# Summing the two halves of a rotary embedding in TensorE's accumulator instead of on VectorE

## The chip, the cores and the metric

The kernel runs on one core of a Trainium2 chip. The time is the device time of one execution in microseconds (us), the median of several runs. The core has a matrix engine (TensorE, PE in the rows, with its weight loads shown apart as PEld), three elementwise engines (VectorE is DVE, ScalarE is ACT, GpSimd is POOL) and a queue for transfers (SyncE, SP). Each engine works through its own list of instructions in order, and semaphores make one wait for another.

## The reference, cut to what matters

One layer of a transformer on x of shape (8, 512, 128): a layer norm, causal attention with 16 heads of size 8, a residual, a second layer norm, and a routed spline network with a last layer norm and residual. What the change touches is the rotation of the queries and keys:

```python
qkv = x @ w_qkv.T                        # per head: q, k, v of size 8
q = _rms_norm(q, q_norm_w)
k = _rms_norm(k, k_norm_w)
q_out = concatenate([q1 * cos - q2 * sin, q2 * cos + q1 * sin], axis=-1)
k_out = concatenate([k1 * cos - k2 * sin, k2 * cos + k1 * sin], axis=-1)
attn = softmax(where(causal, -inf, einsum('bhqd,bhkd->bhqk', q, k) * scale))
```

A rotated head is a cosine part (each element times its own cosine) plus a sine part (the other half of the head times the signed sine). All data are float32.

## The kernel before, in words

The kernel is written engine by engine, with waits on semaphores by hand. The work goes over eight batches of 512 tokens, that is four tiles (t) of 128 tokens by 128 features. A body of twenty steps (s = 0 to 19) handles batch b: attention of b in four groups of four heads (five score blocks each), the preparation of batch b + 2 (norm, projection, head norm, rotation, splitting into bf16 parts), and the end of batch b - 1 (output projection, second norm, router). Body 0 begins at about 51 us of the span; the rotations of batches 2 to 7 lie in bodies 0 to 5. Batches 0 and 1 are prepared ahead of the bodies, in a prologue.

The rotation of batch i goes through four engines. VectorE writes the normed heads into zn (line 960) and the cosine part into qkr (`rotate_cos`, line 969). GpSimd writes the sine part into sq (`rotate_sin`, line 1376, two instructions). VectorE adds the two in place (`rotate_sum`, line 974), in step 15 of the body, just ahead of `choose_cluster` (lines 1086 to 1110), which picks the router's cluster of batch b - 1 and needs the values that GpSimd computes in `lines` (lines 1409, 1413, 1416). TensorE transposes the queries in step 17 and the keys in step 19 (`qk_transposed`, line 370, four tiles each). Both go into the same PSUM bank psA in bodies 0 to 5, so the second transposition waits until VectorE has read the first. VectorE's `split` (lines 983, 985, 987; steps 18 and 19) reads the bank into bf16 parts; its second instruction, line 985, is the last to read the bank. Line 974's tile sq is also where `head_sums` (line 942) puts the squares for the norm of the next batch.

A transposition is a product with the identity with TensorE's transpose flag set; the tile is the stationary operand and the identity is moving:

```python
ins = nc.tensor.transpose(dst[:, t * P:(t + 1) * P], s, ident)
```

The order is fixed by the code. Bodies 0, 1 and 5 to 7 are written out on every engine; bodies 2 to 4 are a hardware loop (`over_batches`, line 256), with registers for the batch number. The bodies exist twice, behind a branch on a flag that is read at run time (`either`, line 265): one form for large weights, which doesn't run here, and the plain form. TensorE reads the flag after the transpositions of batch 1.

Of the kernel before, what the change touches and what calls it, by code (L numbers as in the profile page):

```python
# [36 lines left out]
ALU = mybir.AluOpType  # L37
# [3 lines left out]
P = 128  # L41
B, T, D = 8, 512, 128
# [72 lines left out]
def build(nc, x_d, wqkv_d, wproj_d, sig_d, cw1_d, tab_d, vec_d, const_d, out_d):  # L115
    with ExitStack() as ctx:
# [6 lines left out]
        def sem(name):  # L123
# [87 lines left out]
        (const_in, w_in, x0_in, x1_in, xr_in, out_done, scr_done,  # L211
         wsc_ready, rope_ready, zeros_ready,
         stat1, mv1, ln1, r01, nw1, xn_ready, t1_done, xnT_done, z_done, z_copied, sq_done,
         ss_done, lnq, rq0, nwq, rq_done, zn_done, rope_a, rope_b, qkr_done,
         kt_done, p1_done, rest_done, p2_done, parts_done,
         s_ready, exp_done, masks_ready, v_moved, v_ready, pv_done, o_copied, ot_done, rec_done, on_done,
         op_done, onT_done, pr_done, x1_done,
# [5 lines left out]
            "const_in w_in x0_in x1_in xr_in out_done scr_done "  # L223
            "wsc_ready rope_ready zeros_ready "
            "stat1 mv1 ln1 r01 nw1 xn_ready t1_done xnT_done z_done z_copied sq_done "
            "ss_done lnq rq0 nwq rq_done zn_done rope_a rope_b qkr_done "
            "kt_done p1_done rest_done p2_done parts_done "
            "s_ready exp_done masks_ready v_moved v_ready pv_done o_copied ot_done rec_done on_done "
            "op_done onT_done pr_done x1_done "
# [25 lines left out]

        def over_batches(eng, body):

            for b in range(2):
                body(b)
            with eng.Fori(2, B - 3) as b:  # L260
                body(b)
            for b in range(B - 3, B):
                body(b)

        def either(eng, main):
# [16 lines left out]
        def later(i, n):  # L282

            return i >= n if isinstance(i, int) else True
# [82 lines left out]
        def _(pe):  # L367
# [22 lines left out]

            def qk_transposed(i, qk):
                if qk == 0:
                    pe.wait_ge(qkr_done, i + 1)
                    if later(i, 1):
                        pe.wait_ge(z_copied, (i + 1) * TT)
                    if later(i, 4):
                        pe.wait_ge(got_copied, 2 * i - 6)
                elif later(i, 2):
                    pe.wait_ge(rest_done, 2 * i + 1)
                transposes(heads_bank(i, qk), [qkr[:, t, qk, :] for t in range(TT)]).then_inc(kt_done, 1)  # L400

            def maxima(b, j):

# [409 lines left out]
        def _(dve):  # L813
# [122 lines left out]
            def head_sums(i, a):  # L936

                ts = slice(2 * a, 2 * a + 2)
                dve.wait_ge(z_copied, i * TT + (2 * a + 2))
                if later(i, 1):  # L940
                    dve.wait_ge(ss_done, 2 * i + (a - 1))
                ncv.tensor_tensor(sq[:, ts, :], zqk[:, ts, :], zqk[:, ts, :], ALU.mult).then_inc(sq_done, 1)  # L942
                dve.wait_ge(sq_done, 2 * i + (a + 1))
                if later(i, 1):
                    dve.wait_ge(nwq, 3 * i)
                n = 2 * 2 * H
                ncv.tensor_reduce(rr[:, 0, a * n:(a + 1) * n], sq[:, ts, :].rearrange("p t (g d) -> p (t g) d", d=HD),
                                  axis=AX.X, op=ALU.add).then_inc(ss_done, 1)

            def head_norm(i):  # L950
                dve.wait_ge(rq0, i + 1)
                if later(i, 1):
                    dve.wait_ge(zn_done, i)
                refine(rr[:, 0, :], 1.0 / HD, EPS_RMS, rr[:, 1, :], rr, nwq, i)

                dve.wait_ge(nwq, 3 * i + 3)
                if later(i, 1):
                    dve.wait_ge(rope_b, i)
                    dve.wait_ge(qkr_done, i)
                ncv.tensor_tensor(zn[:, :, :].rearrange("p t (g d) -> p (t g) d", d=HD),  # L960
                                  zqk[:, :, :].rearrange("p t (g d) -> p (t g) d", d=HD),
                                  rr[:, 4, :].unsqueeze(2).broadcast_to([P, TT * 2 * H, HD]), ALU.mult)\
                   .then_inc(zn_done, 1)

            def rotate_cos(i):
# [1 line left out]
                if later(i, 1):  # L967
                    dve.wait_ge(kt_done, 2 * i)
                ncv.tensor_tensor(q4, z4, cw.broadcast_to([P, 2 * TT, H, HD]), ALU.mult).then_inc(rope_a, 1)

            def rotate_sum(i):
                dve.wait_ge(rope_a, i + 1)
                dve.wait_ge(rope_b, i + 1)
                ncv.tensor_tensor(q4, q4, b4, ALU.add).then_inc(qkr_done, 1)  # L974

            def split(i, qk):

# [241 lines left out]
            def body(b, exact):  # L1219
                k = place(b)  # L1220
                for s in range(NQ * SLOTS):
# [41 lines left out]
                    if s == 15:  # L1263
                        normalise(b, 1)
                        if k >= 1:
                            gates_start(b - 1, 0)
                        copy_quad(b, 2)
                        if k < B - 2:
                            rotate_sum(b + 2)
                    if s == 16 and 1 <= k < B - 1:  # L1270
                        choose_cluster(b - 1)
                    if s == 18:
# [55 lines left out]
            head_norm(0)  # L1328
            rotate_cos(0)
            copy_norm(1)  # L1330
            rotate_sum(0)
            split(0, 0)
            split(0, 1)
            prepare_masks()
# [2 lines left out]
            head_norm(1)  # L1337
            rotate_cos(1)
            norm1_stats(2)
            rotate_sum(1)  # L1340
            split(1, 0)
            split(1, 1)
            norm1(2)
# [13 lines left out]
        def _(pool):  # L1357
# [11 lines left out]
            def rotate_sin(i):  # L1369

                pool.wait_ge(zn_done, i + 1)
                if later(i, 1):
                    pool.wait_ge(qkr_done, i)
                half = HD // 2
                for a, c in ((0, half), (half, 0)):
                    ins = ncg.tensor_tensor(b4[:, :, :, a:a + half], z4[:, :, :, c:c + half],  # L1376
                                            sw[:, :, :, a:a + half].broadcast_to([P, 2 * TT, H, half]), ALU.mult)
                ins.then_inc(rope_b, 1)
# [218 lines left out]
```

## Time and profile before

| what | value |
|---|---|
| median of 3 runs | 415.98 us (415.01, 415.98, 417.72) |
| the profiled execution's own time | 417.87 us |
| its span, first to last instruction | 415.6 us |
| mean granted TensorE clock | 0.837 of full speed |
| busy: TensorE, VectorE, ScalarE, GpSimd | 279.1, 333.3, 225.7, 162.2 us |

The span and all durations come from the one profiled execution. An engine's busy share is a mean over a prologue (to about 51 us), six bodies that prepare a later batch (to about 275 us) and a tail. The granted clock has two levels, 1.2 and 2.4 GHz, shown as 0.50 and 1.00; a value between them is a mean over a stretch that holds both.

### The profile page before, as it was taken

The page shows a single profiled execution, that of the slowest core. Times are in us where ns is not written, and L with a number is a line of the kernel's source. Part 1 is how long each engine was busy: PE and PEld are TensorE (multiplying, and loading weights), DVE is VectorE, ACT ScalarE, POOL GpSimd, SP SyncE. Part 2 cuts the span into 40 slices and gives each one's busy share as a digit, 9 for nine tenths or more (in the row PEclk, how much of TensorE's full clock was granted, in tenths as well). Part 3 has the DMA queues.
Part 4 walks back from the last instruction along what each step waited for, and adds up shares of the span by engine and source line. Part 5 has one row for each costly group of instructions (what it writes and reads, how often), then busy time and mean ns, then how long its engine had stood idle before and what let it go on. Part 6 is the DMA issues. An engine that isn't in the chain of part 4 may idle for free.

```text
span 415.6 us, 7543 instructions
## 1 busy us (share of the span) xinstructions
PE 279.1 (67%) x2416; PEld 129.6 (31%) x2416; DVE 333.3 (80%) x957; ACT 225.7 (54%) x353; POOL 162.2 (39%) x166
## 2 busy tenths in 40 slices
PE   0631289789769987998798799957978684060010
PEld 0230123244334443444344344523433243040010
DVE  4778753865989789898988977889469878989987
ACT  1302078848755875686487568765796582014000
POOL 8123410330345143316505341657125342734640
PEclk9958559989997998999999889989898995555555
DMA  7205451224205211511431061142110000000311
GB/s 203 74 1 192 120 187 43 74 93 138 60 18 182 85 41 35 193 38 38 151 96 55 3 225 40 39 151 77 40 39 2 0 2 1 0 0 2 101 51 50
DMA packets 33826, 30.57 MB, mean 74 GB/s; under 512 B 3456, under 2 KB 31744, under 8 KB 33792
## 3 DMA queue, kind: packets, MB, share of 16 engines
q1 hardware_dynamic: 33792, 30.15, 23.4%
q8 instruction: 17, 0.28, 0.3%
q14 instruction: 17, 0.14, 0.1%
HBM read 15.46 MB, written 14.68 MB: 73 GB/s over the span
## 4 chain that ended last, share of the span: by engine, by line
DVE 44%; PE 29%; issue 13%; ACT 6%; POOL 5%; DMA 1%; DVEq 0%; SPq 0%; ACTq 0%; POOLq 0%
PE psO L468 8%; PE psS L437 5%; PE psA L388 4%; PE psC L370 4%; ACT pt L664 3%; PE psA L370 3%; DVE qkr L974 2%; DVE cell L1089 2%; POOL sq L1376 2%; DVE cell L1092 2%; DVE step L1086 2%; DVE sq L942 2%; PE psC L488 2%; DVE zn L960 2%; DVE oT L1023 2%
## 5 line engine op out<-in xcount | busy, mean ns | idle before, releaser
L664 ACT ACTIVATE pt<-psS 128x1024 f32<-128x1024 f32 x160 | 160.9, 1023 | 67.0 <-PE psS L451 66.0
L468 PE MATMUL psO<-pt,vaug 128*32 128x512 f32 (+3 forms) x1024 | 101.7, 472 | 0.0
L437 PE MATMUL psS<-stq,stk 51*128 51x256 bf16 (+3 forms) x512 | 69.7, 320 | 10.2 <-ACT pt L664 7.1
L451 PE MATMUL psS<-sooner_b,later_b 64*128 64x256 bf16 (+1 forms) x320 | 45.8, 264 | 0.0
L437 PEld LDWEIGHTS psS<-stq,stk 51*128 51x128 bf16 x512 | 21.0, 96 | 64.9 <-issue 39.7
L1376 POOL TENSOR_TENSOR sq<-zn,swt 128x512 f32<-128x512 f32 x16 | 24.9, 1574 | 41.5 <-DVE zn L960 41.5
L1384 POOL TENSOR_TENSOR parts<-rest,parts 128x512 bf16<-128x512 f32 x16 | 18.5, 1158 | 49.7 <-DVE parts L987 49.7
L370 PE MATMUL psC<-const,oT 128*128 128x128 f32 x128 | 21.8, 297 | 14.8 <-DVE sc L1065 5.8
L370 PE MATMUL psA<-const,qkr 128*128 128x128 f32 x52 | 10.5, 336 | 30.6 <-DVE qkr L974 16.8
L1429 POOL TENSOR_TENSOR xf<-xf,const 128x512 f32<-128x512 f32 (+1 forms) x8 | 8.4, 1055 | 57.5 <-DVE xf L1056 57.5
L468 PEld LDWEIGHTS psO<-pt,vaug 128*32 128x32 f32 x1024 | 20.7, 110 | 27.4 <-issue 27.3
L1393 POOL TENSOR_TENSOR vaug<-vtok,const 128x128 f32<-128x128 f32 x32 | 15.2, 477 | 33.2 <-PE psO L468 33.2
L1023 DVE COPY oT<-psO 128x512 f32<-128x512 f32 x32 | 21.8, 683 | 6.7 <-PE psO L468 6.2
L388 PE MATMUL psA<-wqkv,xnT 128*128 128x384 f32 x52 | 24.8, 561 | 0.8 <-DVE xnT L934 0.8
L370 PEld LDWEIGHTS psC<-const,oT 128*128 128x128 f32 x128 | 16.0, 153 | 24.1 <-DVE oT L1023 12.5
L942 DVE TENSOR_TENSOR sq<-zqk 128x512 f32<-128x512 f32 x16 | 14.1, 878 | 7.8 <-ACT vtok L657 7.8
L656 ACT ACTIVATE zqk<-psA 128x256 f32<-128x256 f32 x26 | 10.1, 388 | 17.1 <-PE psA L388 17.0
L451 PEld LDWEIGHTS psS<-sooner_b,later_b 64*128 64x128 bf16 x320 | 17.4, 99 | 5.7 <-issue 1.5
L1409 POOL TENSOR_TENSOR line<-u,const 128x224 f32<-128x224 f32 x16 | 9.5, 594 | 23.5 <-DVE u L1078 22.6
L370 PEld LDWEIGHTS psA<-const,qkr 128*128 128x128 f32 x52 | 6.7, 165 | 35.5 <-DVE qkr L974 18.8
L370 PE MATMUL psA<-const,hot 128*128 128x128 f32 x16 | 4.0, 338 | 19.7 <-DVE hot L1120 19.7
L527 PE MATMUL psA<-tab,hotT 64*128 64x193 f32 x60 | 15.7, 388 | 1.5 <-ACT hotT L689 0.9
(172 smaller groups left out, 581.3 us busy)
## 6 DMA issues: line engine op xcount, KB each, us to landing
stacks<-parts SPq DMA_DIRECT2D x16, 384.0 KB, 2.6
stq<-stacks SPq DMA_DIRECT2D x64, 96.0 KB, 2.2
stk<-stacks SPq DMA_DIRECT2D x64, 96.0 KB, 2.3
stacks<-parts SPq DMA_DIRECT2D x16, 256.0 KB, 2.8
xs<-x SPq DMA_DIRECT2D x8, 256.0 KB, 4.4
stacks<-parts SPq DMA_DIRECT2D x16, 128.0 KB, 2.6
out<-xs SPq DMA_DIRECT2D x8, 256.0 KB, 2.4
wqkv<-w_qkv_t SPq DMA_DIRECT2D x1, 192.0 KB, 4.2
```

What stands on the lines that cost most here:

```text
L370: ins = nc.tensor.transpose(dst[:, t * P:(t + 1) * P], s, ident)
L388: nc.tensor.matmul(projection_bank(i, t)[:, 0:3 * D], xnT[:, t * P:(t + 1) * P], wqkv[:, :], start=True, stop=True).then_inc(z_done, 1)
L437: nc.tensor.matmul(bank[:, at:at + T - kb * P], stk[64 * hh:64 * hh + SROWS, j, gg, kb * P:(kb + 1) * P], stq[64 * hh:64 * hh + SROWS, j, ...
L451: ins = nc.tensor.matmul(out, later_b[rows, :], sooner_b[rows, :].unsqueeze(1).broadcast_to([64] + shape), start=False, stop=True)
L468: ins = nc.tensor.matmul(psO[32 * c:32 * c + VW, j % 2, kb * P:T], vaug[:, kb, 4 * j + c, :], pt[:, j % 2, u * SW + off:u * SW + off + T - ...
L527: ins = nc.tensor.matmul(bank[:, u * 256:u * 256 + TABW], hotT[half, u * P:(u + 1) * P], tab[half, :], start=True, stop=True)
L664: nc.scalar.activation(pt[:, j % 2, s * SW:(s + 1) * SW], psS[:, (j * SLOTS + s) % 2, :], ACT.Exp).then_inc(exp_done, 1)
L942: ncv.tensor_tensor(sq[:, ts, :], zqk[:, ts, :], zqk[:, ts, :], ALU.mult).then_inc(sq_done, 1)
L1023: ncv.tensor_copy(oT[:, j % 2, :], psO[:, j % 2, :]).then_inc(o_copied, 1)
L1376: ins = ncg.tensor_tensor(b4[:, :, :, a:a + half], z4[:, :, :, c:c + half], sw[:, :, :, a:a + half].broadcast_to([P, 2 * TT, H, half]), AL ...
L1384: ncg.tensor_tensor(parts[:, qk, 2, :], rest[:, qk, :], parts[:, qk, 1, :], ALU.subtract)\
L1393: ncg.tensor_tensor(vaug[:, :, 4 * j:4 * j + 4, 0:HD], v, one.unsqueeze(1).broadcast_to([P, TT, 4, HD]), ALU.mult)\
```

## The change: what it does, and its diff

`rotate_sum` goes. TensorE multiplies the cosine part of a tile with the identity and opens an accumulation in PSUM, and then multiplies the sine part with the identity and closes it; the bank holds the transposed sum. These are plain float32 products without the transpose flag, eight for each call of `qk_transposed` where there were four transpositions. The semaphore of the sum goes with it: TensorE waits for the cosine part (`rope_a`) and the sine part (`rope_b`) themselves, and what waited for the sum before it overwrote sq or zn now waits for the transposition or for the parts. The hardware loop goes too: all eight bodies are written out.

```diff
@@ over_batches
-            for b in range(2):
-                body(b)
-            with eng.Fori(2, B - 3) as b:
-                body(b)
-            for b in range(B - 3, B):
+            for b in range(B):
                 body(b)
@@ TensorE, qk_transposed(i, qk)
                 if qk == 0:
-                    pe.wait_ge(qkr_done, i + 1)
+                    pe.wait_ge(rope_a, i + 1)
+                    pe.wait_ge(rope_b, i + 1)
...
-                transposes(heads_bank(i, qk), [qkr[:, t, qk, :] for t in range(TT)]).then_inc(kt_done, 1)
+                bank = heads_bank(i, qk)
+                for t in range(TT):
+                    nc.tensor.matmul(bank[:, t * P:(t + 1) * P], qkr[:, t, qk, :], ident, start=True, stop=False)
+                    ins = nc.tensor.matmul(bank[:, t * P:(t + 1) * P], sq[:, t, qk * D:(qk + 1) * D], ident,
+                                           start=False, stop=True)
+                ins.then_inc(kt_done, 1)
@@ VectorE, head_sums(i, a)
                 if later(i, 1):
                     dve.wait_ge(ss_done, 2 * i + (a - 1))
+                    dve.wait_ge(kt_done, 2 * i)
@@ VectorE, head_norm(i)
                 if later(i, 1):
+                    dve.wait_ge(rope_a, i)
                     dve.wait_ge(rope_b, i)
-                    dve.wait_ge(qkr_done, i)
@@ VectorE
-            def rotate_sum(i):
-                dve.wait_ge(rope_a, i + 1)
-                dve.wait_ge(rope_b, i + 1)
-                ncv.tensor_tensor(q4, q4, b4, ALU.add).then_inc(qkr_done, 1)
@@ VectorE, body, s == 15
                         copy_quad(b, 2)
-                        if k < B - 2:
-                            rotate_sum(b + 2)
@@ VectorE, prologue
-            rotate_sum(0)
...
-            rotate_sum(1)
@@ GpSimd, rotate_sin(i)
                 if later(i, 1):
-                    pool.wait_ge(qkr_done, i)
+                    pool.wait_ge(kt_done, 2 * i)
```

VectorE's list at step 15 of a body before (oT is a copy of the attention's output, L974 the sum, L1086 to L1092 the begin of `choose_cluster`):

```order
L1078 TENSOR_SCALAR u<-gate 128x32
L1023 COPY oT<-psO 128x512
L974 TENSOR_TENSOR qkr<-qkr,sq 128x1024
L1086 TENSOR_TENSOR step<-u,const 128x256
L1089 TENSOR_TENSOR cell<-step 128x224
L1092 TENSOR_TENSOR cell<-cell,line 128x224
```

In the changed kernel L974 is gone from this place and the step of L1086 follows the copy at once; the lines after it stay in their order.

TensorE's list from step 17 to step 19 of a body before (L370 on qkr are the transpositions of queries and keys, L437 and L451 the scores, L468 the product with the values):

```order
L370 MATMUL psA<-const,qkr 128x128 x4
L370 MATMUL psC<-const,oT 128x128 x4
L437 MATMUL psS<-stq,stk 128x512 x2
L451 MATMUL psS<-sooner_b,later_b 128x128 x2
L468 MATMUL psO<-pt,vaug 32x384 x4
L437 MATMUL psS<-stq,stk 128x384 x2
L437 MATMUL psS<-stq,stk 128x128 x2
L451 MATMUL psS<-sooner_b,later_b 128x2x128 x2
L468 MATMUL psO<-pt,vaug 32x128 x4
```

The same place in the changed kernel, from the last of the four pairs of the queries to the first of the four pairs of the keys:

```order
L399 MATMUL psA<-const,qkr 128x128
L400 MATMUL psA<-const,sq 128x128
L366 MATMUL psC<-const,oT 128x128 x4
L439 MATMUL psS<-stq,stk 128x512 x2
L453 MATMUL psS<-sooner_b,later_b 128x128 x2
L470 MATMUL psO<-pt,vaug 32x384 x4
L439 MATMUL psS<-stq,stk 128x384 x2
L439 MATMUL psS<-stq,stk 128x128 x2
L453 MATMUL psS<-sooner_b,later_b 128x2x128 x2
L470 MATMUL psO<-pt,vaug 32x128 x4
L399 MATMUL psA<-const,qkr 128x128
L400 MATMUL psA<-const,sq 128x128
```

Where four transpositions stood there are now four pairs of products; nothing else changes its place.

## Rows read from the trace of the kernel before

**Rows 1.** Windows, one sum to the next: length; busy PE, PEld, DVE, ACT, POOL; clock; DMA
```profile
192.50:229.00 36.50, 31.48 (x310) 14.63 (x302) 33.41 (x96) 25.94 (x43) 14.47 (x18) 1.00 0.27 86
```

**Rows 2.** Timeline, VectorE in body 3: start, duration, line, operation, tiles, shapes
```profile
192.53 1.22 DVE L974 TENSOR_TENSOR qkr<-qkr,sq 128x1024 f32<-128x1024 f32 x1
193.67 0.84 DVE L1086 TENSOR_TENSOR step<-u,const 128x256 f32<-128x256 f32 x1
195.28 0.39 DVE L1092 TENSOR_TENSOR cell<-cell,line 128x224 f32<-128x224 f32 x1
198.94 0.69 DVE L985 TENSOR_TENSOR rest<-psA,parts 128x512 f32<-128x512 f32 x1
200.50 0.68 DVE L983 CAST parts<-psA 128x512 bf16<-128x512 f32 x1
```

**Rows 3.** Timeline, TensorE in body 3 (in brackets idle before, and its releaser)
```profile
193.93 0.66 PE L370 MATMUL psA<-const,qkr 128*128 128x128 f32 x4
196.55 0.43 PE L468 MATMUL psO<-pt,vaug 128*32 128x128 f32 x8
199.69 0.66 PE L370 MATMUL psA<-const,qkr 128*128 128x128 f32 x4 [2.71 <-DVE rest L985]
200.28 0.39 PE L437 MATMUL psS<-stq,stk 51*128 51x512 bf16 x2
203.86 0.39 PE L437 MATMUL psS<-stq,stk 51*128 51x256 bf16 x4
```

**Rows 4.** Timeline, TensorE, four plain float32 products (eight records), clock high, then low
```profile
135.67 1.16 PE L488 MATMUL psC<-wproj,turned 128*128 128x128 f32 x8
136.76 0.39 PE L437 MATMUL psS<-stq,stk 51*128 51x384 bf16 x4
...
349.62 2.08 PE L488 MATMUL psC<-wproj,turned 128*128 128x128 f32 x8 [0.69 <-ACT turned L669]
```

**Rows 5.** Timeline, GpSimd in body 3, `lines` beside the sum, then without it
```profile
192.74 1.49 POOL L1413 TENSOR_TENSOR line<-line,dk 128x224 f32<-128x224 f32 x1
194.31 0.68 POOL L1416 TENSOR_TENSOR line<-line,vec 128x224 f32<-128x224 f32 x1
...
205.85 0.63 POOL L1413 TENSOR_TENSOR line<-line,dk 128x224 f32<-128x224 f32 x1
```

**Rows 6.** Timeline, TensorE in bodies 1, 2 and 4 from the second transposition on
```profile
124.22 1.12 PE L370 MATMUL psA<-const,qkr 128*128 128x128 f32 x4 [2.84 <-DVE rest L985]
130.12 0.39 PE L437 MATMUL psS<-stq,stk 51*128 51x256 bf16 x4
...
162.42 0.66 PE L370 MATMUL psA<-const,qkr 128*128 128x128 f32 x4 [2.71 <-DVE rest L985]
167.38 0.39 PE L437 MATMUL psS<-stq,stk 51*128 51x256 bf16 x4
...
236.15 1.12 PE L370 MATMUL psA<-const,qkr 128*128 128x128 f32 x4 [2.71 <-DVE rest L985]
242.25 0.49 PE L437 MATMUL psS<-stq,stk 51*128 51x256 bf16 x4
```

**Rows 7.** Timeline, VectorE, the residual's wait for TensorE in bodies 2 to 5
```profile
136.99 0.69 DVE L1040 TENSOR_TENSOR xs<-psC,xs 128x512 f32 x1 [1.58 <-PE psC L488]
174.25 0.69 DVE L1040 TENSOR_TENSOR xs<-psC,xs 128x512 f32 x1 [0.94 <-PE psC L488]
210.72 0.69 DVE L1040 TENSOR_TENSOR xs<-psC,xs 128x512 f32 x1 [0.20 <-PE psC L488]
249.10 0.69 DVE L1040 TENSOR_TENSOR xs<-psC,xs 128x512 f32<-128x512 f32 x1 [1.69 <-PE psC L488]
```

**Rows 8.** Timeline, TensorE in the prologue and at the first scores
```profile
28.15 1.97 PE L370 MATMUL psS<-const,qkr 128*128 128x128 f32 x8 [5.65 <-DVE qkr L974]
46.53 1.11 PE L370 MATMUL psA<-const,qkr 128*128 128x128 f32 x4 [13.40 <-DVE qkr L974]
51.38 0.61 PE L437 MATMUL psS<-stq,stk 51*128 51x512 bf16 x2 [2.88 <-issue]
```

More of the change, by code:

```diff
@@ L213, in build @@
          stat1, mv1, ln1, r01, nw1, xn_ready, t1_done, xnT_done, z_done, z_copied, sq_done,
-         ss_done, lnq, rq0, nwq, rq_done, zn_done, rope_a, rope_b, qkr_done,
+         ss_done, lnq, rq0, nwq, rq_done, zn_done, rope_a, rope_b,
          kt_done, p1_done, rest_done, p2_done, parts_done,
@@ L225, in build @@
             "stat1 mv1 ln1 r01 nw1 xn_ready t1_done xnT_done z_done z_copied sq_done "
-            "ss_done lnq rq0 nwq rq_done zn_done rope_a rope_b qkr_done "
+            "ss_done lnq rq0 nwq rq_done zn_done rope_a rope_b "
             "kt_done p1_done rest_done p2_done parts_done "
```

## The prediction

> **What bounds the kernel now.** I read the windows first, then the timelines of the two engines that pass the rotated heads to each other. A body is 36.5 us from one sum to the next, and in body 3 VectorE is busy for 33.4 of that and TensorE for 31.5, with ScalarE at 25.9 [rows 1]. Neither of the first two is idle for long, and the chain of waits hops between them: the sum (L974, 1.22 us) lies on VectorE ahead of `choose_cluster`, then comes the read of the queries' bank (ends at 198.94 + 0.69 = 199.63) [rows 2], and TensorE, which finished step 19's work at 196.55 + 0.43 = 196.98, has stood idle 2.71 us for exactly that read before it transposes the keys [rows 3]. VectorE takes up the keys at 200.50 [rows 2] and is then nearly without a pause to the next sum: in body 4 it waits 0.20 us for the residual [rows 7]. So in a body with TensorE at its high clock, VectorE's list sets the length, and what TensorE does before the keys is hidden in a gap.
>
> The clock makes the bodies differ. After a gap of 2.71 to 2.84 us the granted clock falls to its low level in bodies 1, 2 and 4 but not in body 3. From the keys' transposition to the scores of the next body's step 1 it is 5.90, 4.96 and 6.10 us in bodies 1, 2 and 4 [rows 6], against 203.86 - 199.69 = 4.17 in body 3, of which 0.62 is a wait for VectorE's copy (estimate: from the x4 rows in between; without it 3.55) [rows 3]. The low clock costs 2.35, 1.4 and 2.55 us there. VectorE feels it as longer waits for the residual one body later: 1.58, 0.94 and 1.69 us in bodies 2, 3 and 5 [rows 7].
>
> **The change part by part.**
>
> *The sum goes.* The next instruction started 193.67 - 192.53 = 1.14 us after the sum did [rows 2]; that is the most that `choose_cluster` can start earlier in a body. It meets GpSimd's `lines` at L1092. Beside the sum L1413 took 1.49 us, elsewhere 0.63 [rows 5]. If it takes 0.63 without the sum, the values are there at 192.74 + 0.63 + 0.08 + 0.68 = 194.13, and VectorE wants them at 195.28 - 1.14 = 194.14. I leave 0.1 for that and take 1.05 us: the queries' bank is read by 198.58 instead of 199.63.
>
> *Eight products for four transpositions.* Four plain float32 products of this shape keep TensorE for 136.76 - 135.67 = 1.09 us at the high clock and 2.08 at the low [rows 4]; eight are 2.18 or 4.16. Four transpositions hold it for 200.28 - 199.69 = 0.59 [rows 3]. So each call adds 1.59 us, twelve calls in six bodies. The queries' call has its cover: TensorE finishes step 19 at 196.98 + 1.59 = 198.57, when the bank is read (198.58). Without the 2.71 us gap it would cost all its 1.59. The keys' call has no cover on TensorE's side: it runs from 198.6 to about 200.85, 0.07 us of drain included (0.66 against 0.59 before), and VectorE, which took the keys at 200.50, now waits until 200.9 or so, 0.4 to 0.45 us later than before. What is queued behind that wait is all the rest of VectorE's body. The nearest rows bound the price of eight products from both sides: 1.2 us (twice four transpositions) and 4.16 (low clock). I take 2.18 since L488 is the same shape with the same loads and no flag.
>
> Here a rule speaks against the change. The Trainium skill, "Perfetto Trace Analysis", section Transposes, asks that a logical transposition use the transpose and not a standard product. The rows agree on the price, 0.59 against 1.09 us for four tiles [rows 3, 4]; by the rule alone all of the added time would be lost, which is the third rival below.
>
> *The gap closes, and the clock with it.* With 1.59 us more work before the gap and 1.05 us less wait after it, 2.71 becomes about 0 in bodies 2 to 4 and at most about 0.7 in body 1. None of the rows shows the clock falling without a gap of 2.7 us or more. So I count the low stretches of bodies 1, 2 and 4 as gone, up to the wait of VectorE that they cause.
>
> *The prologue.* Two pairs of calls stand in it without cover, and the clock is low there: eight transpositions took 1.97 us at 28.15, and the first scores take 0.61 where 0.39 stands in body 3 [rows 3, 8]. Each pair is sixteen products, 4.4 us high or 8.3 low, and begins 1.2 us earlier since the sum is not waited for. The first pair ends 1.1 to 5 us later than before, the second adds about the same, but VectorE reads the queries meanwhile, TensorE can read the flag behind the last products (2.88 us of idle before the first scores [rows 8]), and a clock that rises during the pairs gives back up to about 2 us that the first body loses now (estimate, from the 1.4 to 2.55 above). Ends: 0 and +6. I take +1.0, near the lower end, because three of the four effects push that way.
>
> *The moved waits.* `rope_b` is done before TensorE comes to the queries in bodies 1 to 5; in body 0 TensorE gains the sum's 1.2 us and pays 1.59. `head_sums` and GpSimd's `rotate_sin` now wait for the transposition of the batch before, which is a quarter of a body or more in the past: 0, and if that cover were gone, one keys' call (2.2 us) per body. The loop's end is 0: body 3 lies inside the loop and shows no pause on either engine that isn't a wait named here [rows 1 to 3]; were each turn of the loop to hide half a us, taking it away would give 1.5.
>
> The sum, body by body:
> - prologue +1.0;
> - body 0 to 1: +0.5, the keys' call as in body 3;
> - body 1 to 2: the residual's wait of 1.58 goes, the keys end 0.1 later (124.22 - 1.05 + 2.25 = 125.4 against 125.3, which was at the low clock): -1.5;
> - body 2 to 3: the wait of 0.94 goes, +0.45: -0.5;
> - body 3 to 4: nothing to regain: +0.45;
> - body 4 to 5: VectorE has less to do in body 5, so between the wait of 1.69 and the whole 2.55 comes back, less 0.1: -2.0;
> - body 5 into the tail: +0.3, between body 1's 0.1 and body 3's 0.45.
>
> Together -1.75 us. The profiled execution's 417.87 becomes 416.1. That execution is 1.9 us above the median of the runs, so on the median of 415.98 the forecast is **414.2 us**. A measurement of this kernel can tell about 1%, 4.2 us, from no change.
>
> **The rivals.**
>
> *The values of `lines` become the wait (slower).* VectorE's first steps of `choose_cluster` take two SBUF inputs as the sum did, and they will now lie where the sum lay beside L1413. If L1413 still takes 1.49 us, the values come at 194.99 as before, VectorE waits at L1092 for 0.85, and only about 0.2 of the sum's time is won. The keys' call then starts 0.9 us later in each of bodies 1 to 5: +4.5, so 418.7 us. It decides when L1413 takes more than about 0.7 us. For: 1.49 beside the sum. Against: 0.63 in the other call of `lines`, which also meets L1086 and L1089 on VectorE [rows 5]. The Trainium skill, "SBUF — State Buffer", section Who interferes with whom, says that such an instruction and a GpSimd one that reads SBUF exclude each other for a whole instruction; by that rule L1413 waits for one short step of 0.6 to 0.8 us, which would put the time between this rival and the forecast. With the prologue at its upper end it is 423. Chance 0.25.
>
> *The products are cheap (faster).* If eight pass in about 1.2 us, as two sets of transpositions do, the keys end 0.55 us earlier than before in a body instead of 0.45 later: -1.0 in bodies 0, 2, 3 and 5, and with the prologue at 0 and all of 2.55 back it is -1.75 - 4.0 - 1.0 - 0.55 = -7.3, 408.7; about 410 with one of these missing. For: weight loads overlap. Against: L488 shows eight records for four such products. Chance 0.2.
>
> *All added products land on the chain.* TensorE would then be the bound: 16 calls x 1.59 - 8 sums x 1.14 = +16.3, 432 us. For: the rule on transpositions. Against: the gap of 2.71 us [rows 3] takes the queries' call. Chance 0.05.
>
> *It does nothing:* what the sum gives, the keys take, and the low clock stays random: 416. Chance 0.05.
>
> **How the numbers follow.** The forecast has 0.45, and the two rivals beside it 0.25 and 0.2. The range of 409.5 to 420.5 reaches to most of the cheap case and to the `lines` case with a middling prologue; the upper end of both, the 432, and the lowest cheap case are left out. Faster by over 1% is below 411.8: most of the cheap case and a little of the forecast, 0.19. Slower by over 1% is above 420.1: the 432, the worse part of the `lines` case, 0.17. Within 1%: 0.64.
>
> **What would show it.** In the profile of the changed kernel: L1413's successor at 0.63 or 1.49; sixteen records per call in 2.2 us; the idle time ahead of the keys' call under 1 us, and the granted clock at 1.00 through bodies 1 to 5; VectorE idle about 1.5 us before it reads the keys; the sum-to-sum period replaced by 36.5 to 37 us in each of bodies 1 to 4; the first scores at 51 to 54 us. The forecast fails if the clock still falls in the bodies, if the prologue comes out several us longer, or if VectorE's wait at L1092 is back.

## The result: 1.3% slower, and outside the range

| | before | changed |
|---|---|---|
| median of 4 runs each, same chip | 416.08 us | 421.37 us |
| lowest, highest | 415.01, 417.72 | 420.20, 422.18 |
| ratio, 95% interval | | 1.0126 (1.0096 to 1.0155) |
| span of the profiled execution | 415.6 us | 420.4 us |

I had forecast 414.2 us, with 409.5 to 420.5 as the range. The measured median lies 0.9 us above the range and 7.2 above the forecast. In what follows a ratio compares undisturbed runs alone, while a median is over all runs of a kernel; where the two disagree, the ratio counts, and a difference "by the ratio" is its share of 416 us.

**The profile after.** From the page: busy time and share of the span of two engines (with their instructions), and the granted clock in 40 slices.

```profile
PE 298.1 (71%) x2608; PEld 152.0 (36%) x2608; DVE 318.7 (76%) x949; ACT 225.3 (54%) x353; POOL 157.7 (38%) x166
PEclk9957668999999997999999699999898996555555
```

Where the 4.8 us of span went shows when one operation is followed through both traces. `zn`, the head norm on VectorE, starts 4.86 us later in body 0 (82.89 against 78.03), and the last head copy of all 4.79 us later (350.09 against 345.30). So the loss is made before body 0 and the bodies come out even (with what writing out the loop gives there, below). Windows from one `zn` to the next, bodies 0 to 4 (length; busy PE, PEld, DVE, ACT, POOL; clock; DMA), before:

```profile
78.03:111.36 33.33, 29.54 (x276) 12.71 (x274) 22.74 (x67) 22.92 (x36) 9.43 (x10) 0.95 0.30 96
111.36:149.56 38.20, 32.48 (x302) 14.54 (x294) 33.64 (x95) 25.09 (x40) 14.56 (x17) 0.91 0.27 84
149.56:186.82 37.26, 32.86 (x306) 15.37 (x302) 33.42 (x94) 25.91 (x42) 14.45 (x17) 0.95 0.27 85
186.82:223.29 36.47, 31.44 (x306) 14.63 (x302) 33.37 (x94) 25.91 (x42) 14.44 (x17) 1.00 0.27 86
223.29:259.82 36.53, 32.50 (x291) 15.23 (x287) 29.70 (x77) 24.48 (x38) 14.44 (x17) 0.91 0.28 87
```

and after:

```profile
82.89:116.06 33.17, 30.78 (x300) 15.13 (x298) 21.39 (x66) 22.90 (x36) 9.42 (x10) 1.00 0.31 97
116.06:152.24 36.18, 32.78 (x326) 16.17 (x318) 30.93 (x94) 24.90 (x40) 13.56 (x17) 1.00 0.28 88
152.24:191.13 38.89, 37.18 (x330) 18.46 (x326) 31.13 (x94) 25.92 (x42) 13.56 (x17) 0.91 0.27 82
191.13:227.26 36.13, 34.15 (x330) 17.46 (x326) 30.88 (x93) 25.69 (x42) 13.56 (x17) 1.00 0.28 88
227.26:264.53 37.27, 35.68 (x315) 17.82 (x311) 27.98 (x77) 24.59 (x38) 13.64 (x17) 0.91 0.28 86
```

VectorE's busy time fell by 2.5 us in body 3 (33.37 to 30.88) and the body by 0.34. Only 1.22 of it is the sum: 0.42 is L1086, which took 0.84 us beside it [rows 2], and 0.88 is an operation that was longer in the loop (see the experiments). TensorE's busy time rose by 2.7. A body is long where the clock column is low, and that moved from bodies 1, 2 and 4 to bodies 2 and 4.

Body 3 of the changed kernel on VectorE (what answers to [rows 2]):

```profile
196.82 0.42 DVE L1084 TENSOR_TENSOR step<-u,const 128x256 f32<-128x256 f32 x1
198.55 0.39 DVE L1090 TENSOR_TENSOR cell<-cell,line 128x224 f32<-128x224 f32 x1 [0.58 <-POOL line L1410]
202.22 0.69 DVE L983 TENSOR_TENSOR rest<-psA,parts 128x512 f32<-128x512 f32 x1
205.05 0.69 DVE L981 CAST parts<-psA 128x512 bf16<-128x512 f32 x1 [1.19 <-PE psA L400]
```

on GpSimd (for [rows 5]):

```profile
196.38 0.57 POOL L1403 TENSOR_TENSOR line<-u,const 128x224 f32<-128x224 f32 x1
197.03 0.68 POOL L1407 TENSOR_TENSOR line<-line,dk 128x224 f32<-128x224 f32 x1
197.79 0.65 POOL L1410 TENSOR_TENSOR line<-line,vec 128x224 f32<-128x224 f32 x1
```

and on TensorE (for [rows 3]; the keys' first products, and what follows their last):

```profile
202.96 0.49 PE L399 MATMUL psA<-const,qkr 128*128 128x128 f32 x2 [0.28 <-DVE rest L983]
...
204.95 0.39 PE L439 MATMUL psS<-stq,stk 51*128 51x512 bf16 x2
```

VectorE has two new waits: 0.58 us for the lines (and 0.59 in their second call of the body, at 211.83) and 1.19 us for the keys. TensorE's gap of 2.71 us [rows 3] is down to 0.28. Eight products keep TensorE for 204.95 - 202.96 = 1.99 us; I had 2.18.

TensorE in the prologue (for [rows 8]):

```profile
45.75 0.77 PE L399 MATMUL psA<-const,qkr 128*128 128x128 f32 x2 [11.61 <-POOL sq L1370]
...
51.16 0.39 PE L400 MATMUL psC<-const,sq 128*128 128x128 f32 x2
53.69 0.39 PE L439 MATMUL psS<-stq,stk 51*128 51x512 bf16 x2 [2.14 <-issue]
...
55.26 0.28 PE L439 MATMUL psS<-stq,stk 51*128 51x256 bf16 x2 [0.79 <-ACT pt L666]
57.86 0.39 PE L439 MATMUL psS<-stq,stk 51*128 51x256 bf16 x2 [2.32 <-issue]
...
59.59 0.61 PE L439 MATMUL psS<-stq,stk 51*128 51x384 bf16 x4 [0.59 <-ACT pt L666]
```

The second pair of groups begins 0.78 us earlier than before and ends about 3 us later. Then comes what no row of before has: in the middle of the first scores TensorE stands still for 2.32 us and waits for nothing that the profile names ("issue").

### The profile page after: what moved, and what is told of

The parts are those of the page before. It is cut to its first block, busy times and chain, and to the rows that moved or that the text cites. A ratio compares the mean times of both kernels' runs of the same rounds, so it can differ in the third digit from the quotient of the medians.

```text
span 420.4 us, 7306 instructions
## 1 busy us (share of the span) xinstructions
PE 298.1 (71%) x2608; PEld 152.0 (36%) x2608; DVE 318.7 (76%) x949; ACT 225.3 (54%) x353; POOL 157.7 (38%) x166
## 4 chain that ended last, share of the span: by engine, by line
PE 39%; DVE 39%; ACT 8%; issue 7%; POOL 5%; DMA 1%; DVEq 0%; SPq 0%; POOLq 0%; ACTq 0%
PE psO L470 10%; PE psS L439 6%; PE psA L384 4%; ACT pt L666 4%; PE psC L366 4%; PE psA L399 3%; PE psA L400 2%; DVE oT L1021 2%; PE psC L490 2%; PE psS L453 2%; DVE zn L963 2%; DVE cell L1090 2%; DVE rest L983 2%; DVE sq L945 2%; DVE parts L981 2%
## 5 line engine op out<-in xcount | busy, mean ns | idle before, releaser
L470 PE MATMUL psO<-pt,vaug 128*32 128x512 f32 (+3 forms) x1024 | 100.4, 467 | 0.0
L399 PE MATMUL psA<-const,qkr 128*128 128x128 f32 x104 | 22.7, 301 | 14.8 <-POOL sq L1370 11.6
L1423 POOL TENSOR_TENSOR xf<-xf,const 128x512 f32<-128x512 f32 x8 | 8.4, 1054 | 56.6 <-DVE xf L1054 56.6
L981 DVE CAST parts<-psA 128x512 bf16<-128x512 f32 x13 | 9.0, 689 | 20.6 <-PE psA L400 20.6
L399 PEld LDWEIGHTS psA<-const,qkr 128*128 128x128 f32 x104 | 16.9, 204 | 20.1 <-issue 17.6
L366 PEld LDWEIGHTS psC<-const,oT 128*128 128x128 f32 x128 | 14.8, 146 | 25.7 <-DVE oT L1021 14.2
L400 PE MATMUL psA<-const,sq 128*128 128x128 f32 x104 | 21.1, 286 | 0.0
L945 DVE TENSOR_TENSOR sq<-zqk 128x512 f32<-128x512 f32 x16 | 13.0, 814 | 7.8 <-ACT vtok L659 7.8
L529 PE MATMUL psA<-tab,hotT 64*128 64x193 f32 x60 | 17.2, 417 | 1.5 <-ACT hotT L691 0.9
```

The lines of the kernel that those rows point to most:

```text
L399: nc.tensor.matmul(bank[:, t * P:(t + 1) * P], qkr[:, t, qk, :], ident, start=True, stop=False)
L400: ins = nc.tensor.matmul(bank[:, t * P:(t + 1) * P], sq[:, t, qk * D:(qk + 1) * D], ident, start=False, stop=True)
L470: ins = nc.tensor.matmul(psO[32 * c:32 * c + VW, j % 2, kb * P:T], vaug[:, kb, 4 * j + c, :], pt[:, j % 2, u * SW + off:u * SW + off + T - ...
```

## The experiments

The edit of each is against the changed kernel unless another is named. "Before" is measured beside each on the same chip and is 415.6 to 415.9 us. e13 to e15 ran on another chip than e1 to e12, so across the two groups only ratios are compared.

| kernel | median us | ratio to before (95%) |
|---|---|---|
| e1 products, loop kept | 419.23 | 1.0085 (1.0055 to 1.0115) |
| e2 no products, loop written out | 412.25 | 0.9944 (0.9910 to 0.9977) |
| e3 products from batch 2 on | 413.81 | 0.9961 (0.9936 to 0.9986) |
| e4 e3 with the loop kept | 415.30 | 0.9995 (0.9970 to 1.0021) |
| e5 changed, plain form first | 417.62 | 1.0046 (1.0021 to 1.0070) |
| e6 e2, plain form first | 411.02 | 0.9893 (0.9860 to 0.9925) |
| e7 e3, lines in two operations | 412.62 | 0.9918 (0.9885 to 0.9950) |
| e8 e3, queries alone by products | 414.98 | 0.9866 (0.9797 to 0.9936) |
| e9 e6, tail in the arm | 409.60 | 0.9883 (0.9845 to 0.9921) |
| e12 e9 frame, products from batch 2 on | 412.75 | 0.9930 (0.9897 to 0.9962) |
| e15 e9 frame, products everywhere | 416.16 | 1.0008 (0.9992 to 1.0025) |
| e13 e9, two-step lines | 405.64 | 0.9760 (0.9724 to 0.9796) |
| e14 e12, two-step lines | 407.81 | 0.9796 (0.9757 to 0.9835) |
| e10 e9 frame, queries by products | 406.89 | 0.9731 (0.9675 to 0.9787) |
| e11 e10, two-step lines | **400.49** | 0.9652 (0.9608 to 0.9695) |

### The two halves of the diff apart (e1 to e4)

The change does two things: the products, and bodies 2 to 4 written out instead of looped over.

```diff
-            for b in range(B):            # e1, e4; e2 makes the opposite edit in the kernel before
+            for b in range(2):
+                body(b)
+            with eng.Fori(2, B - 3) as b:
+                body(b)
+            for b in range(B - 3, B):
```

```diff
             def qk_transposed(i, qk):     # e3, e4; rotate_sum(0) and rotate_sum(1) stand again on VectorE
+                summed = isinstance(i, int) and i < 2
...
+                if summed:
+                    transposes(bank, [qkr[:, t, qk, :] for t in range(TT)]).then_inc(kt_done, 1)
+                    return
```

e1: 

> The accumulating products as in the change, but bodies 2 to 4 stay in the hardware loop. Theory U (written-out program): the changed kernel lost 4.9 us before its first head copy, of which the 2.32 us pause of PE in the middle of the first scores, and some of the low clock after it, come from the longer program; without it about 418 us (before 416.1, changed 421.4). Theory P (uncovered products): all of the loss is the second pair of product groups in the prologue, 45.75 to about 51.5 us in place of 46.53 to 48.5; then it stays at 421 us, and the pause is still there.

e2: 

> The kernel before with nothing changed but the loop written out: sum on VectorE, transposes on TensorE. Theory U: the pause shows in the first scores here too, and the time is about 419 us. Theory P: no pause, 416 us, equal to before within 1 us.

e3: 

> The changed kernel, but batches 0 and 1 (the two of the prologue) are summed on VectorE and transposed, as before. Theory U: the pause stays or moves, since the program is still written out; about 418 to 419 us. Theory P: the prologue's loss of 4.9 us goes and the bodies come out even as in the changed kernel's trace, so 416 to 417 us.

e4: 

> Both: the loop kept, the sum on VectorE for batches 0 and 1, the products for batches 2 to 7. Theories U and P together: the prologue is that of the kernel before, and what the bodies give shows alone: 416 us if they come out even as in the changed kernel's trace (1 to 2: -2.0, 2 to 3: +1.6, 4 to 5: +0.7), 413 us if their loss there was only the place of the low-clock stretches, as my prediction's terms for the bodies (-2.75) had it.

Measured: 419.23, 412.25, 413.81, 415.30 us. Writing out the loop alone is **faster** by 0.6%, 2.3 us by the ratio (the medians lie 3.4 apart), which neither theory had. e1 lies between its two forecasts, e3 below both of its, and e4 at the 416 us of bodies that come out even. The pause is in none of e2 to e4, and e1 has 0.16 us of it, so theory U as I put it (any longer program pauses) is wrong, and so is P's half sentence that the pause stays in e1. By the ratios the products of the first two batches cost 3.7 us with the loop (e1 against e4) and 6.9 without it (the changed kernel against e3); only the second holds the pause. The products of the other six batches cost -0.2 us (e4 against before, an interval that spans zero) and +0.7 (e3 against e2, intervals that overlap): no gain in either that can be told from noise.

A turn of the loop has a price in the traces of e3 and e4, from `zn` to `zn` in body 2, with the clock at 1.00:

```profile
146.86:183.00 36.14, 34.15 (x330) 17.46 (x326) 30.89 (x93) 25.72 (x42) 13.56 (x17) 1.00 0.28 88
```

```profile
148.02:184.77 36.75, 34.23 (x330) 17.47 (x326) 31.84 (x93) 25.79 (x42) 13.51 (x17) 1.00 0.27 86
```

The first is e3, written out; the second, e4, is 0.61 us longer. Three turns at that make 1.8 of the 2.3 us. VectorE is busy 0.95 us longer in e4 with the same 93 operations, and one of them accounts for 0.87 of it: `u`, the small operation that `lines` waits for. In e4 it starts just behind GpSimd's `vtok` and lasts as long as that one, in e3 just ahead of it:

```profile
165.50 1.04 POOL L1414 TENSOR_TENSOR vtok<-vtok,const 128x512 f32<-128x512 f32 x1
165.53 1.05 DVE L1092 TENSOR_SCALAR u<-gate 128x32 f32<-128x32 f32 x1
...
164.35 0.18 DVE L1088 TENSOR_SCALAR u<-gate 128x32 f32<-128x32 f32 x1
164.40 1.04 POOL L1410 TENSOR_TENSOR vtok<-vtok,const 128x512 f32<-128x512 f32 x1
```

It is so in all nine turns of the three kernels with the loop (before, e1, e4: 0.02 or 0.03 us behind, 1.05 or 1.06 us long), and in no body of e2, e3 or the changed kernel (0.04 or 0.05 us ahead, 0.18 us long). So the loop's price shows in these rows as a collision of two engines, and not as a pause at the end of a turn. No run tested this alone, and why the order of the two turns round in the loop no row says.

### The pause (e5, e6, e8)

```diff
-            with eng.If(far > 0):
-                main(True)
-            with eng.Else():
+            with eng.If(far < 1):
                 main(False)
+            with eng.Else():
+                main(True)
```

e5: 

> The changed kernel, but the plain form is the arm that follows the branch, and the exact form (which doesn't run) the one that is jumped to. Theory U (PE waits for code after its jump): the 2.32 us pause of PE in the first scores goes, and some of the 2.14 us ahead of them; with the low clock that follows the pause 2.9 us less than 421.4, so 418 to 419 us. Rival D (the pause is a wait for data of the first stacks): the pause stays where it is and the time is 421 us.

e6 (the same edit in e2): 

> The kernel before with the loop written out (412.3 us measured) and the plain form as the arm that follows the branch. Theory U: the 2.6 us ahead of the first scores gets shorter by about 1 us, 411 us, unless the jump that now stands behind the loop costs as much. Rival D: 412 us.

Measured: 417.62 and 411.02 us; by the ratios that is 3.3 and 2.1 us less. In e5 TensorE goes from the last product into the first scores without any idle time, and there is no pause after:

```profile
53.83 0.39 PE L400 MATMUL psC<-const,sq 128*128 128x128 f32 x2
54.15 0.39 PE L439 MATMUL psS<-stq,stk 51*128 51x512 bf16 x2
```

The stacks' data are the same in both, so rival D falls. That the pause belongs to the jump and to where the code behind it lies was shown once more by chance. In e8 (its edit is in the next part) the same jump lands elsewhere, and the pause sits inside the first pair of scores, 2.91 us, and comes on top of the 2.70 ahead of them:

```profile
51.14 0.61 PE L447 MATMUL psS<-stq,stk 51*128 51x512 bf16 x1 [2.70 <-issue]
54.66 0.58 PE L447 MATMUL psS<-stq,stk 51*128 51x512 bf16 x1 [2.91 <-issue]
```

In the changed kernel's stretch 53.7 to 57.9 us the DMA view has one packet of the instruction queue. The stretch 51.4 to 58 of the kernel before has one as well, without a pause. So that TensorE waits for code fits all runs (the pause stands at another place in another program, most have none, and it goes with the jump), but which fetch is late, no row names.

### The bodies: lines or keys (e7, e8)

```diff
             def lines(i, r):               # e7, operands in short; dc[:, 1] = knot - j * dk, once, on VectorE
-                ncg.tensor_tensor(line, u7, j, ALU.subtract)
-                ncg.tensor_tensor(line, line, dk, ALU.mult)
-                ncg.tensor_tensor(line, line, knot, ALU.add)
+                ncg.tensor_tensor(line, u7, dk, ALU.mult)
+                ncg.tensor_tensor(line, line, dc[:, 1], ALU.add)
```

```diff
+                summed = (isinstance(i, int) and i < 2) or qk == 1      # e8
...
+                    ncv.tensor_tensor(qkr[:, :, 1, :], qkr[:, :, 1, :], sq[:, :, D:2 * D], ALU.add)\
+                       .then_inc(qkr_done, 1)                           # in rotate_sum, for i >= 2
```

e7: 

> The changed kernel with batches 0 and 1 summed as before (413.8 us measured), and the lines on POOL in two operations in place of three, with the constant part worked out once. Theory L (with the sum gone VectorE stands still for the lines, 0.58 us twice in each of six bodies, and this is what ate the sum's 1.22 us): the wait goes and the time falls by 4 to 6 us, 408 to 410 us. Theory K (the keys' products, of 1.2 us at least ahead of VectorE's copy, end last in any case): the wait moves to the keys, and the time is 412 to 414 us.

e8: 

> The same kernel of 413.8 us, but in the bodies only the queries are summed by products; the keys' half is summed on VectorE (an operation of 0.69 us by its size) and transposed. Theory K: VectorE's wait for the keys (1.2 to 2.0 us each body in the changed kernel) goes, and the half sum fills part of the wait for the lines; 0.5 to 1 us a body less, 408 to 411 us. Theory L: the half sum costs what the wait for the lines had hidden, 413 to 415 us.

Measured: 412.62 us, and 414.98 us of which the pause is part. e7 won 1.8 us by the ratio and lies in theory K's range. e8 decides nothing: its median lies in theory L's range and its ratio of 0.9866, about 410 us, in theory K's, with a wide interval. Both were repeated in a frame without the jump.

### A frame without the jump (e9, e12, e15, e13, e14)

```diff
                 over_batches(pe, lambda b: body(b, exact))
+                last_ones()                # so on TensorE, ScalarE and VectorE, on top of the plain form first
 
             either(pe, main)
-            last_ones()
```

e9: 

> No products at all: the kernel before, loop written out, plain form first, and the work behind the loop taken into each arm, so that no engine jumps over the exact form before the tail. With the plain form first the head got 2.7 us shorter but the tail 1.7 us longer (411.0 us in all). Theory U: the tail's 1.7 us were the jump again and go too, 409.3 us. Rival: they were something else (the clock), 411 us.

e12: 

> In the same frame, all accumulating products from batch 2 on, as in the change, lines in three operations. This is the clean price of the products in the bodies, against the kernel without any: Theories K and L: the sum's 1.22 us goes from VectorE's queue, but its waits for keys and lines grow by more; 1 to 2 us slower, 410.5 to 411.5 us. By my prediction's terms for the bodies it would be 2.75 us faster, 406.5 us.

e15: 

> The changed kernel in the frame without the jump: all products, also in batches 0 and 1, against 412.8 us with the sum there. The uncovered products of the prologue: two groups of eight before each of the two first batches' copies, about 0.9 us more per group at the low clock of these stretches, less the sum's 1.22 us and its hand-over twice: 2.5 to 4 us more, 415.3 to 416.8 us. If the 4.9 us that the changed kernel lost there were mostly the pause and the low clock behind it: 414 us.

e13: 

> No products, the frame without the jump (409.6 us measured), lines in two operations. VectorE's waits for the lines are 4.2 us in all there, 2.3 of them in the bodies. If they are on the path: 405.5 to 407.5 us, and then part of the gain of the best version so far (400.5 us) is the lines' own. If the work behind them was hidden: 409 us.

e14: 

> All products from batch 2 on (412.8 us measured), lines in two operations. Theory L (the lines' wait, 7.1 us in all, ate the sum): 406 to 408 us, below the kernel without products. Theory K (the keys' products, 15.0 us of VectorE's waits, ate it): at most what the lines give without products, 410 to 411.5 us, and still slower than the kernel with the lines alone.

Measured: 409.60, 412.75, 416.16, 405.64, 407.81 us. e9's median came out as theory U had it; its ratio is only 0.4 us better than e6's, so there the trace has to tell (last section). By the ratios the products cost 2.0 us in the bodies (e12 against e9), 1.5 with the lines mended on both sides (e14 against e13), and 3.2 in the prologue (e15 against e12, clear of noise). The intervals of the two pairs for the bodies overlap. e3 against e2 has the same sign, e4 against before has not. So it is shown that the products gain nothing in the bodies, and not how much they lose. e13 and e15 lie in their forecasts.

e14's 407.81 us lies in the range that I had written down for theory L, and e12's median lies 1.25 us above its forecast. What speaks against theory L is e13, which ran beside e14: the lines are worth 5.1 us without the products (e13 against e9) and 5.6 with them (e14 against e12), so that about half a us of them, within the noise, belongs to the missing sum; and with the lines' wait gone the products still gain nothing. (In the kernels with the jump the lines gave only 1.8 us, e7 against e3; why stays open.) What ate the sum's gain is the wait for the heads' banks, the keys' above all (theory K). VectorE's waits from 62 to 262 us (instruction and whom it waits for: total, times, longest) in e9,

```profile
DVE parts L979 <- PE psA L366: 3.1, 3, 2.1
DVE cell L1088 <- POOL line L1412: 2.3, 4, 0.6
```

in e12,

```profile
DVE parts L993 <- PE psA L407: 13.8, 8, 3.0
DVE cell L1102 <- POOL line L1424: 5.3, 9, 0.6
```

and in e14, where the lines are not in the list any more:

```profile
DVE parts L996 <- PE psA L408: 13.8, 7, 3.0
```

Six sums of 1.23 us, 7.4 in all, left VectorE's queue. Its waits for the heads' banks grew by 10.7 us (11.9 with body 5, whose keys come behind this stretch) and those for the lines by 3.0; some other waits shrank. Body 1 at the same clock, in e9,

```profile
108.52:144.41 35.89, 31.59 (x302) 13.47 (x294) 32.39 (x94) 25.02 (x40) 14.40 (x17) 0.95 0.28 89
```

and in e12:

```profile
106.77:143.37 36.60, 34.22 (x326) 16.34 (x318) 30.99 (x94) 25.00 (x40) 13.57 (x17) 0.95 0.28 88
```

VectorE is busy 1.4 us less, and the body is 0.71 us longer.

How much a body loses depends on the clock. (A low stretch is one at the clock's lower level.) Of bodies 2 and 3, one has a low stretch ahead of the queries' transposition in e13 (the first two rows) and in e14 (the other two), and one has none:

```profile
144.07:180.21 36.14, 34.43 (x306) 15.75 (x302) 32.38 (x94) 25.93 (x42) 13.15 (x15) 0.91 0.28 89
180.21:215.82 35.61, 31.40 (x306) 14.62 (x302) 32.37 (x95) 25.82 (x42) 13.14 (x15) 1.00 0.28 90
144.11:180.11 36.00, 34.16 (x330) 17.46 (x326) 31.56 (x94) 25.79 (x42) 12.35 (x15) 1.00 0.28 89
180.11:219.00 38.89, 37.18 (x330) 18.43 (x326) 31.40 (x94) 25.94 (x42) 12.34 (x15) 0.91 0.26 82
```

At the full clock the products cost 36.00 - 35.61 = 0.39 us in such a body, with the low stretch 38.89 - 36.14 = 2.75. In that body of e14 VectorE waits 2.09 us for the queries and then 2.01 for the keys, in the body at full clock 1.33 for the keys alone, and in these bodies of e13 for neither. Bodies of 38.9 to 39.0 us with a low stretch stand in the changed kernel, e3, e5 and e15 too. So where the low stretches happen to lie is part of the differences above. That TensorE's gap had been cover for them as well, until the products filled it, fits these rows; no run tested it.

### The version that beats both (e10, e11)

e10: 

> In that frame, batches 0 and 1 as before, from batch 2 the queries by products and the keys' half summed on VectorE. Theory K: PE's pause of 2.9 us in the first scores, seen in this version with the exact form first, is gone, and the bodies are as there, 0.5 to 2 us shorter in all than those without products: 407.5 to 409 us. Rival: nothing is left of a gain, 409 to 410 us.

e11: 

> The same with the lines in two operations on POOL. Theory L: VectorE's remaining wait for the lines (4.2 us in all with the half sum) goes, 2 to 3 us less: 405 to 407 us. Rival: VectorE then waits for something of PE's in that place, 408 us.

Measured: 406.89 and 400.49 us, both below their forecasts; e11 gains 3.3 us on e10 by the ratio. Only the queries, which have TensorE's gap as cover, are summed by products. The keys' half is summed on VectorE (0.68 us), where it also covers most of the lines' wait (in e10 2.3 us from 62 to 262 us, as in e9, against e12's 5.3). All three middle bodies of e11 are at full clock; body 1:

```profile
106.42:141.51 35.09, 31.35 (x314) 14.71 (x306) 31.85 (x95) 24.91 (x40) 12.60 (x15) 1.00 0.29 92
```

e11 is 3.5% faster than before by its ratio. Of that, the frame (loop, jump, tail) gives 1.2%, the lines another 1.2 (e13 against e9), and the queries' products the last 1.1 (e11 against e13).

## Why the prediction was wrong

**The step that failed first is the prologue's term, "I take +1.0".** It measured +4.9 at body 0 in the profiled execution, inside its ends of 0 and +6 but near the other one. That is 3.9 us of the miss; another 2.7 are the bodies' terms, -2.75 in all, where -0.1 was measured. From `zn` of batch 0 to the first head copy the changed kernel takes 48.25 us, before it was 42.67: +5.6, of which 0.7 is given back by an earlier start. Three parts make it up. The first pair of groups: +1.2. The second pair up to the first scores: +1.8. From the first scores to the first head copy: +2.6, the 2.32 us pause and the low clock behind it. The first two are uncovered products: 3.2 us by e15 against e12. For them I had named four effects, three of which push the term down, and none did so by much. The flag's read did not hide behind the products: the idle time ahead of the first scores is 2.14 us, it was 2.88 [rows 8]. It was not the flag's read in the first place, since e6 reads the same flag and has no idle time there; it is the jump. The clock did rise during the second pair, and the first scores at 53.69 take 0.39 instead of 0.61 us, but after the pause the clock fell again and nothing was given back. The third part, the pause, I had not bounded at all. It is a cost of the jump in this one program: e2, e3 and e7 are written out too, jump, and have none. By the ratios the changed kernel is 4.9 us above e15; less the 2.5 us that the frame gives without products (e9 against e2), that is about 2.4 us, an estimate near the 2.6 of the trace.

**"The gap closes, and the clock with it"** is half right. The gap did close (2.71 to 0.28 us) and the clock no longer falls there. But it falls at another place, after a wait for the scores' copy that the other kernels have too, and after which it had not fallen before (in e9, without any products, it does in body 3; row of body 2, then 3, then 4 of the changed kernel):

```profile
155.37 0.75 PE L366 MATMUL psC<-const,oT 128*128 128x128 f32 x4 [1.29 <-DVE sc L1063]
...
194.26 0.63 PE L366 MATMUL psC<-const,oT 128*128 128x128 f32 x4 [1.28 <-DVE sc L1063]
...
230.40 0.69 PE L366 MATMUL psC<-const,oT 128*128 128x128 f32 x4 [1.28 <-DVE sc L1063]
```

The windows on both sides of the first one show the clock at 1.00 and then at 0.50:

```profile
148.00:155.60 7.60, 6.19 (x64) 3.11 (x57) 6.95 (x18) 5.96 (x10) 2.52 (x2) 1.00 0.12 34
155.70:162.50 6.80, 6.80 (x40) 2.64 (x38) 5.38 (x16) 3.56 (x4) 3.58 (x6) 0.50 0.11 32
```

The same 1.28 us wait led to a fall in bodies 2 and 4 and not in body 3. My terms of -1.5, -0.5 and -2.0 for bodies 1 to 2, 2 to 3 and 4 to 5 rested on this. They measured -2.0, +1.6 and +0.7. My sentence that no row shows the clock falling without a gap of 2.7 us was a pattern of one execution.

**The eight products** were sized well (2.18 us forecast, 1.99 measured), and the keys' wait of 1.19 us is near the 1.5 I named. But their net cost in a body at equal clock is 0.4 to 0.7 us (e12 against e9 in bodies 1 and 2, e14 against e13 at full clock), where I had 0.1 to 0.45, and 2.75 in a body with a low stretch, which I had counted as gone.

**The `lines` rival** (418.7 us) was right that VectorE would wait for the lines and wrong on the reason. L1407 takes 0.68 us and no longer 1.49 [rows 5], as the forecast had it. Yet L1084 took 0.42 us where I had carried over 0.84 [rows 2], so VectorE came to the lines 0.42 us sooner than I worked out and stood 0.58 us. This cost little: against the head copy ahead of it the start of L1090 moved up by 1.02 us, and the forecast had 1.05. That the rival's upper figure of 423 lies near the measured time is chance. The trace of before had a row for all of this, in body 6, which prepares no batch and so has no sum; there L1413 takes 0.68 us, L1086 0.42, and VectorE waits the same 0.58:

```profile
305.28 0.39 DVE L1092 TENSOR_TENSOR cell<-cell,line 128x224 f32<-128x224 f32 x1 [0.58 <-POOL line L1416]
```

The Trainium skill, "SBUF — State Buffer", section Who interferes with whom, says that a VectorE instruction with two SBUF inputs contends with a GpSimd one that reads SBUF. The rows agree in part: both 1.49 and 0.84 shrank with the sum gone, but L1084 and L1407 still overlap by 0.21 us in the changed kernel, and neither takes more than 0.06 us longer than where they don't meet.

**"The loop's end is 0"** was wrong in the other direction: 0.61 us a turn, and 2.3 us by the ratio (e2). The end that I had kept open for it, -1.5 us, was the better number. I had looked for a pause, and the price is a longer operation: in each turn of the kernel before `u` (L1078) takes 1.06 us, as at 204.06 in body 4, and 0.18 in body 5, which is written out. Without this gain the changed kernel would be slower still.

The whole difference by the ratios, step by step: -2.3 us for the loop written out (e2), +0.7 for the products in the bodies (e3), +6.9 for those in the prologue with the pause. In the other order it is -0.2 (e4), +3.7 (e1) and +1.7 for writing out the loop: what writing it out gains is lost again where this program meets the pause. The rivals of cheap products and of 432 us are refuted by the 1.99 us and by the bodies that come out even.

## What to carry to other kernels

Work moved off a busy engine is worth what its consumer can start earlier: look for the other input that is then last (here the keys' products, more than three times as long as the transpositions and uncovered), and move only the part that has a gap to hide in. Split a diff that also changes the program's length or its control flow: the written-out loop alone was worth 2.3 us and the jump over an arm that never runs 2.5, together nearly the 5.3 us that the change lost. Look for longer operations as well as for pauses, and for a place in the old trace where the part that goes is already missing. A clock pattern of one execution is not a mechanism; give its recovery a chance, not a term.

## What the runs showed of the hardware

- **A jump on TensorE costs 2.0 to 3.1 us here, and can cost as much again.** Each kernel that jumps to the plain form is idle for 1.99 to 3.14 us ahead of the first scores; e5 and e6 show no such idle time. The Trainium skill, "Runtime: NRT & Kernel Launch", section Instruction fetch mechanics, says that a taken branch out of the fetched window forces a stall; the rows agree on the stall and don't show its reason. A second pause of 2.3 to 2.9 us shows in 2 of the 8 kernels with that jump that were traced through this stretch (changed and e8), at a place that differs with the program.
- **A jump has to go somewhere.** With the plain form first, the head of e6 got 2.7 us shorter, from `zn` of batch 1 to the first head copy (23.70 to 21.02), and its tail 1.7 longer. The last head copy, the first operation of VectorE behind the jump, stands idle 1.64 us for nothing that the profile names; e9, with nothing to do behind the jump, has no such wait (409.60 against 411.02 us in the medians, 0.4 by the ratio). In e6:

```profile
338.46 0.69 DVE L1019 COPY oT<-psO 128x512 f32<-128x512 f32 x1 [1.64 <-issue]
```

- **A small VectorE operation can last as long as a GpSimd one that started just before it:** `u` took 1.05 us when it began 0.03 us behind `vtok`, and 0.18 us when it began 0.05 us ahead (e4, e3).
- **TensorE's clock fell to its lower level after waits of 1.28 us as well as 2.7 us**, and not after each of them. In body 4, e12 with a low stretch takes 37.31 us and e3 without one 34.51.
